# Moving half of a shared feed-forward behind the routed experts, beside the mixing of rows, in an attention and mixture-of-experts layer

**Trace summary.** The page is one execution under the profiler, slowest core; times in us unless marked ns, Lnnn a source line. Parts: engine busy times, 40 slices in busy tenths (PEclk is TensorE's granted clock), DMA queues, the critical chain, the costliest instruction groups (busy, mean ns, idle before and its releaser), DMA issues.

```text
span 3183.9 us, 46654 instructions; the slowest of 8 cores (3100.5 to 3183.9 us)
## 1 busy us (share of the span) xinstructions
PE 2538.5 (80%) x17616; PEld 1677.6 (53%) x17616; DVE 840.2 (26%) x1640; ACT 559.9 (18%) x999; POOL 1097.7 (34%) x1136
## 2 busy tenths in 40 slices
PE   5666667679997199999999999977999999689700
PEld 2433333334443177767777666754777666466500
DVE  3444454522211022212122121211222112112166
ACT  2221313111110022211122111111122111111100
POOL 1000000040002255555555555543555555245011
PEclk9676768589998599999999999999999999999955
DMA  9420204380006929989997999999211189948866
GB/s 214 135 66 8 60 27 74 73 225 27 27 27 118 179 57 178 187 164 174 170 210 126 185 157 178 180 177 181 45 28 28 28 158 187 170 70 140 196 230 247
DMA packets 194678, 407.03 MB, mean 128 GB/s; under 512 B 89968, under 2 KB 90656, under 8 KB 194464
## 3 DMA queue, kind: packets, MB, share of 16 engines
q0 software_dynamic: 157792, 287.82, 52.6%
q1 hardware_dynamic: 36672, 116.24, 10.9%
HBM read 1137.20 MB, written 80.22 MB: 382 GB/s over the span
## 4 chain that ended last, share of the span: by engine, by line
PE 74%; DVE 7%; another core or an unknown queue 7%; DMA 4%; issue 4%; ACT 3%; DVEq 0%; SPq 0%; ACTq 0%; POOL 0%; POOLq 0%
PE b L423 35%; PE b L440 18%; PE b L385 6%; PE b L396 3%; PE b L244 2%; PE b L265 2%; PE b L345 2%; DVE t_st L538 2%; PE b L277 2%; DMA t_fx<-x1d 2%; PE b L310 1%; PE b L314 1%; DMA out<-t_fy 1%; PE b L293 1%
## 5 line engine op out<-in xcount | busy, mean ns | idle before, releaser
L839 POOL DMA_INDIRECT t_wexp<-we,t_idxw x972 | 961.4, 989 | 1144.8 <-PE b L423 453.3
L423 PE MATMUL b<-t_xT,t_wexp 128*128 128x256 bf16 x10368 | 1194.4, 277 | 150.1 <-DVE t_act L750 61.7
L423 PEld LDWEIGHTS b<-t_xT,t_wexp 128*128 128x128 bf16 x10368 | 1021.7, 99 | 318.6 <-issue 183.0
L440 PE MATMUL b<-t_wexp,t_act 128*128 128x512 bf16 x2592 | 567.8, 379 | 22.3 <-DMA t_wexp<-we,t_idxw 22.3
L750 DVE SCALAR_TENSOR_TENSOR t_act<-b,t_bi,t_ga 128x256 bf16<-128x256 f32 x648 | 308.2, 483 | 1036.0 <-ACT t_ga L519 967.9
L519 ACT ACTIVATE t_ga<-b,t_bi 128x256 f32<-128x256 f32 x648 | 301.2, 474 | 1556.2 <-PE b L423 1168.3
L440 PEld LDWEIGHTS b<-t_wexp,t_act 128*128 128x128 bf16 x2592 | 250.6, 98 | 327.9 <-issue 34.2
L385 PE MATMUL b<-t_xn2T,t_ws1b 128*128 128x512 bf16 x1024 | 225.9, 383 | 10.6 <-DVE t_sact L731 10.2
L758 DVE TENSOR_TENSOR t_yb<-b,t_b 128x512 f32<-128x512 f32 x108 | 67.0, 683 | 566.8 <-PE b L440 527.7
L783 POOL DMA_DIRECT2D t_ws1b<-ws x16 | 8.5, 551 | 593.2 <-PE b L265 521.9
L385 PEld LDWEIGHTS b<-t_xn2T,t_ws1b 128*128 128x128 bf16 x1024 | 100.7, 99 | 134.8 <-issue 17.3
(11 more groups left out here) (123 smaller groups left out, 1177.4 us busy)
## 6 DMA issues: line engine op xcount, KB each, us to landing
yg<-t_yb SPq DMA_DIRECT2D x27, 1024.0 KB
t_wexp<-we,t_idxw POOLq DMA_INDIRECT x972
xg<-t_xn2T SPq DMA_DIRECT2D x27, 512.0 KB, 37.4
t_xb<-xg SPq DMA_DIRECT2D x27, 512.0 KB
t_xq<-x SPq DMA_DIRECT2D x4, 2048.0 KB, 17.2
t_watt<-wat POOLq DMA_DIRECT2D x16, 512.0 KB, 47.6
x1d<-t_xq SPq DMA_DIRECT2D x4, 2048.0 KB, 7.3
t_ws1b<-ws POOLq DMA_DIRECT2D x16, 512.0 KB, 12.2
```

Source lines behind the costliest of these rows:

```text
L423: i = t.matmul(bank[u % 3][:, ag * B:(ag + 1) * B], wexp[:, c0:c0 + 128], xT[s % 2][:, j * B:(j + 1) * B], start=(j == 0), stop=(j == NF - 1))
L440: i = t.matmul(bank[4 + 2 * tt + h][:, :], act[:, sc * B + tt * 128:sc * B + (tt + 1) * 128], wexp[:, c0:c0 + 512], start=(sc == 0), stop= ...
L839: g.indirect_dma_start(out=wexp[:, c * 2048:(c + 1) * 2048], out_offset=None, in_=we, in_offset=bass.IndirectOffsetOnAxis(ap=idxw[:, s:s + ...
```

**Old kernel.**

| | before |
|---|---|
| time, median (lowest to highest) | 3233.44 us (3205.05 to 3289.29) |
| the profiled execution's own time | 3185.48 us |
| its span, slowest core (core 5) | 3183.9 us |
| spans of the other cores | 3100.5 to 3179.7 us |
| PE busy | 2538.5 us (80%) |
| DVE, ACT, POOL busy | 840.2, 559.9, 1097.7 us |
| software DMA queue, share of 16 engines | 52.6% |

**Reference program.**

```python
# per core: x is one (2048, 1024) sequence; MODEL_DIM D = 1024, 16 heads, E = 12 experts
x = x + layernorm(attention(layernorm(x)))        # linear attention, then Wo
x = x + layernorm(ffn(layernorm(x)))

def ffn(xf):
    ys = geglu(xf @ Ws1 + bs1) @ Ws2 + bs2        # shared: 1024 -> 2 x 2048 -> 1024, every token
    logits = (xf @ Wr + br) / TAU
    top_val, top_idx = top_k(logits, 2)
    top_w = softmax(top_val)
    h = einsum('nd,edh->enh', xf, We1) + be1      # expert: 1024 -> 2 x 3072 -> 1024, two per token
    yE = einsum('enh,ehd->end', geglu(h), We2) + be2
    yr = einsum('end,ne->nd', yE, w)
    return ys + yr
```

**Change tried.** Quarters 0 and 2 (`EARLY`) of the shared feed-forward stay ahead of the experts; quarters 1 and 3 (`LATE`) run after them. Their transposed rows go to DRAM (`xtd`) and come back into `wexp` in the last block, and the shared weights are loaded a second time, each chunk into the place of an expert chunk that the last block has used. VectorE mixes four tiles between the products of each late up stage, and the four tiles of a late quarter right after their down products, taking the shared result from PSUM. Mixing has three sets of buffers in place of two. A list `PLACE` orders the chunks of `wexp`: the first expert's chunks 0 to 2 load at once, 3 to 6 after the scatter, 7 to 23 one by one behind the up chunks of quarter 2. The first block's up bias is fetched ahead of all weights. The scatter goes tile by tile behind the shared feed-forward's progress, and the prefix counts of the router and the arithmetic on them are laid between the first chunks of quarter 0.

```diff
+EARLY = (0, 2)
+LATE = (1, 3)
+SHARED = EARLY + LATE
+PLACE = [28, 29, 30, 24, 25, 26, 27] + list(range(8, 24)) + list(range(8)) + list(range(31, 36))
...
+    xs = [sb(f"xs{i}", 4 * D, BF16) for i in range(2)]
+    sb("hole", 3 * 2048, BF16)
...
+    def place(c, count=1):
+        return wexp[:, PLACE[c] * 2048:(PLACE[c] + count) * 2048]
+
+    fx = [place(28 + i).bitcast(F32) for i in range(3)]
+    xtL = place(16, 4)
+    sactL = wexp[:, 31 * 2048:35 * 2048]
+    sgaL = wexp[:, 35 * 2048:36 * 2048].bitcast(F32)
+
+    def turn(n):
+        return 16 * (n // 3 + 1)
+
+    def fetched(n):
+        return sum(32 if m // 4 in EARLY else 16 for m in range(n % 3, n + 1, 3))
...
+        def prefix_counts():
+            t.wait_ge(s_rt, 14)
...
+        def shared_up(r, sc):
+            u = NSC * r + sc
+            late = SHARED[r] in LATE
+            if u == 0:
+                t.wait_ge(s_ws1, 16 * NSC)
+            if late:
+                if r == 2:
+                    t.wait_ge(s_wc[sc], 16 * (NB + 1))
+                t.wait_ge(s_xtl, 16)
+            if u >= 2:
+                t.wait_ge(s_sact, u - 1)
+            for ag in range(2):
+                for j in range(NF):
+                    c0 = (PLACE[sc] if late else sc) * 2048 + ag * 1024 + j * 128
+                    x0 = j * 2 * QT + (r - 2) * QT if late else j * T + SHARED[r] * QT
+                    i = t.matmul(bank[2 * (u % 2) + ag][:, :], (wexp if late else ws1b)[:, c0:c0 + 128],
+                                 (xtL if late else xn2T)[:, x0:x0 + QT],
+                                 start=(j == 0), stop=(j == NF - 1))
+            i.then_inc(s_sup, 1)
+
+        def shared_down(r):
+            late = SHARED[r] in LATE
+            t.wait_ge(s_sact, NSC * (r + 1))
+            if not late:
+                t.wait_ge(s_ws2, 16 * NSC // 2)
+            elif r == 2:
+                for k in range(NSC // 2):
+                    t.wait_ge(s_wc[20 + k], 16 * (NB + 1))
+                t.wait_ge(s_ye, 4 * NB)
...
+        for r in range(2):
+            for sc in range(NSC):
+                shared_up(r, sc)
+                if r == 0 and sc == 3:
+                    prefix_counts()
+            shared_down(r)
...
+        for r in range(2, 4):
+            for sc in range(NSC):
+                shared_up(r, sc)
+            shared_down(r)
...
-        a.wait_ge(s_sdn, 8 * NQ)
-        a.wait_ge(s_yshst[0], 8 * NT)
-        a.wait_ge(s_yshst[1], 8 * NT)
         xT_ev(0, 0)
         xT_ev(0, 1)
+        a.wait_ge(s_sdn, 16)
+        a.wait_ge(s_yshst[0], 4 * NT)
+        a.wait_ge(s_yshst[1], 4 * NT)
...
+        a.wait_ge(s_dn, 12 * NB)
+        for r in range(2, 4):
+            for sc in range(NSC):
+                shared_gelu(r, sc)
+                if sc >= 4 and (sc - 4) % 3 == 1:
+                    mix_sqrt(4 * SHARED[r - 2] + (sc - 4) // 3)
+            for i4 in range(4):
+                mix_sqrt(4 * SHARED[r] + i4)
...
-        for n in range(NT):
-            i = n % 2
+        def mix_rows(n):
+            i = n % 3
             y = fy[i][:, :]
-            v.wait_ge(s_ld[i], 32 * (n // 2 + 1))
-            v.wait_ge(s_g[i], 32 * (n // 2 + 1))
+            v.wait_ge(s_ld[i], fetched(n))
+            v.wait_ge(s_g[i], 2 * turn(n))
             v.scalar_tensor_tensor(y, g1[i][:, :], w1[:, n:n + 1], y, ALU.mult, ALU.add).then_inc(s_fa, 1)
             v.wait_ge(s_fa, n + 1)
             v.scalar_tensor_tensor(y, g2[i][:, :], w2[:, n:n + 1], y, ALU.mult, ALU.add).then_inc(s_fb, 1)
+
+        def mix_stats(n):
+            i = n % 3
             v.wait_ge(s_fb, n + 1)
             v.bn_stats(st[:, 12 * i:12 * i + 6], fy[i][:, 0:512])
             v.bn_stats(st[:, 12 * i + 6:12 * i + 12], fy[i][:, 512:1024]).then_inc(s_fst, 1)
             v.wait_ge(s_fst, n + 1)
             v.bn_aggr(mv[:, 2 * i:2 * i + 2], st[:, 12 * i:12 * i + 12]).then_inc(s_fag, 1)
+
+        def mix_out(n):
+            i = n % 3
+            y = fy[i][:, :]
             v.wait_ge(s_fsd, n + 1)
             v.reciprocal(rs[:, i:i + 1], sd[:, i:i + 1]).then_inc(s_frs, 1)
             v.wait_ge(s_frs, n + 1)
             v.tensor_scalar(y, y, mv[:, 2 * i:2 * i + 1], rs[:, i:i + 1], ALU.subtract, ALU.mult).then_inc(s_fn, 1)
             v.wait_ge(s_fn, n + 1)
-            v.tensor_tensor(y, y, fx[i][:, :], ALU.add).then_inc(s_fo, 1)
+            v.tensor_tensor(y, y, fx[i], ALU.add).then_inc(s_fo, 1)
...
+        for r in range(2, 4):
+            for sc in range(NSC):
+                shared_product(r, sc)
+                n = 4 * SHARED[r - 2] + (sc - 4) // 3
+                if sc < 4:
+                    if sc == 0 and r == 3:
+                        mix_out(4 * SHARED[1] - 1)
+                elif (sc - 4) % 3 == 0:
+                    mix_rows(n)
+                elif (sc - 4) % 3 == 1:
+                    mix_stats(n)
+                else:
+                    mix_out(n)
+            for i4 in range(4):
+                n = 4 * SHARED[r] + i4
+                i = n % 3
+                for h in range(2):
+                    v.wait_ge(s_sdn, 8 * r + 2 * i4 + h + 1)
+                    if h == 0:
+                        v.wait_ge(s_out[i], turn(n - 3))
+                    v.tensor_tensor(fy[i][:, h * 512:h * 512 + 512], bank[4 + h][:, :], bs2[:, h * 512:h * 512 + 512],
+                                    ALU.add).then_inc(s_ysh, 1)
+                    if h == 0 and i4 > 0:
+                        mix_out(n - 1)
+                v.wait_ge(s_ysh, 8 * r + 2 * i4 + 2)
+                mix_rows(n)
+                mix_stats(n)
+        mix_out(NT - 1)
...
+                if n < 4:
+                    g.wait_ge(s_sup, 12 + n)
+                elif n < 8:
+                    g.wait_ge(s_sdn, 2 * (n - 3))
+                else:
+                    g.wait_ge(s_sup, NSC + n - 7)
...
+        bias_up(0)
         for s in range(NB):
             for c in range(NCH):
                 if s == 0:
-                    if c == 0:
-                        g.wait_ge(s_sup, NSC * NQ)
-                    elif c == NRC:
-                        g.wait_ge(s_sdn, 8 * NQ)
-                        g.wait_ge(s_yshst[0], 8 * NT)
-                        g.wait_ge(s_yshst[1], 8 * NT)
+                    if c == 3:
                         g.wait_ge(s_scat[0], 16 * 16)
                         g.wait_ge(s_scat[1], 16 * 16)
+                    elif 7 <= c <= 23:
+                        g.wait_ge(s_sup, NSC + min(c - 6, NSC))
+                        if c == 23:
+                            g.wait_ge(s_xts, 16)
+                    elif c == 31:
+                        g.wait_ge(s_sdn, 16)
                 elif c < NRC:
                     g.wait_ge(s_up, NRC * (s - 1) + c + 1)
                 else:
                     g.wait_ge(s_dn, 12 * (s - 1) + c - NRC + 1)
-                g.indirect_dma_start(out=wexp[:, c * 2048:(c + 1) * 2048], out_offset=None, in_=we,
+                g.indirect_dma_start(out=wexp[:, PLACE[c] * 2048:(PLACE[c] + 1) * 2048], out_offset=None, in_=we,
                                      in_offset=bass.IndirectOffsetOnAxis(ap=idxw[:, s:s + 1], axis=0),
                                      element_offset=c * 128 * 2048, bounds_check=last_row,
                                      oob_is_err=False).then_inc(s_wc[c], 16)
             if s == 0:
-                rows(0)
+                g.wait_ge(s_yshst[0], 4 * NT)
+                g.wait_ge(s_yshst[1], 4 * NT)
+                bias_down(0)
             if s + 1 < NB:
                 if s > 0:
                     g.wait_ge(s_ye, 4 * s)
-                rows(s + 1)
-
+                bias_up(s + 1)
+                bias_down(s + 1)
+
+        for c in range(28):
+            if c < NRC:
+                g.wait_ge(s_up, NRC * (NB - 1) + c + 1)
+            else:
+                g.wait_ge(s_dn, 12 * (NB - 1) + c - NRC + 1)
+            if c < 16:
+                cast(place(c), ws1[c], s_wc[c])
+            elif c >= 20:
+                cast(place(c), ws2[c - 20], s_wc[c])
         g.wait_ge(s_yst, 16 * NB)
         for n in range(NT):
-            i = n % 2
-            if n >= 2:
-                g.wait_ge(s_fb, n - 1)
+            i = n % 3
+            if n >= 3:
+                g.wait_ge(s_fb, n - 2)
...
+        s.dma_start(xtd.rearrange("p (j r c) -> p j r c", j=NF, r=2),
+                    xn2T.ap().rearrange("p (j r c) -> p j r c", j=NF, r=4)[:, :, 1::2, :]).then_inc(s_xts, 16)
...
+        s.wait_ge(s_scat[0], 128)
+        s.dma_start(tiles(xs[0]), quarter(xn2d, 2)).then_inc(s_xs[0], 16)
+        for k in range(8):
+            n = 4 * EARLY[k // 4] + k % 4
+            if k == 4:
+                s.wait_ge(s_scat[1], 128)
+                s.dma_start(tiles(xs[1]), quarter(xn2d, 3)).then_inc(s_xs[1], 16)
+                s.wait_ge(s_scat[0], 256)
+                s.wait_ge(s_scat[1], 256)
```

(149 more changed lines are left out.)

99 lines of the change are left out of this document (48 added, 51 removed).

**Predicted.** TensorE was taken to bound the shared feed-forward and experts. Experts ending at 2761 us plus 172, 45, 22 and 15 us gave 3015 us of span; timed runs lie a little higher, so 3045 us, between 2985 and 3115.

**Outcome.** The kernel now needs 5.8% less time.

| | before | after |
|---|---|---|
| time, median (lowest to highest) | 3253.09 us (3205.05 to 3371.97) | 3046.55 us (3030.46 to 3185.76) |
| ratio after to before, 95% interval | | 0.9423 (0.9361 to 0.9485) |
| the profiled execution's own time | 3185.48 us | 3041.32 us |
| its span, slowest core (core 5) | 3183.9 us | 3039.7 us |
| spans of the other cores | 3100.5 to 3179.7 us | 2901.2 to 2991.8 us |

The account below looks back on a forecast made before the run.

Parts of the forecast that it names:

- The products moved away, 172 us: Ahead of the experts: half of the shared products, 172 us, is removed and added again behind them, beside the mixing.
- The step into the experts, 75 us: Ahead of the experts: first gathered rows (14.5 us), a 46.7 us hold and stores of the shared result leave, 75 us.
- The early load of the first expert: At the experts' start: the first expert's weights now arrive during quarter 2; no size of its own.
- The hold behind the queued weights, 45 us: After the experts: first mixed row's gathers queue behind 24 shared-weight chunks; VectorE holds the next products, 45 us of stall.
- Late down stages and last row, 22 + 15 us: At the end: mixing, additions and gathers outlast late down products, 22 us; the last tile's normalisation and store add 15 us.
- The other side: Experts' start and after: holds only move, nothing overlaps behind queued weights, 63 us exposed; about 3290 us, 0.02 to slower.

**Why the prediction was right.**

It forecast 3045 us; 3046.55 was measured, and the kernel is 5.8% faster (ratio 0.9423, 0.9361 to 0.9485). The main cause: half of the shared products, 172 us, left the place ahead of the experts, where they stood alone on the path, and came back behind them, beside a mixing of rows of about 180 us that uses VectorE and the transfers. On the slowest core the experts ended 244 us earlier, and the part behind them grew by only 100 us, from 176 to 276: that is the 144 us of the result. Of the 244 us, 172 are the products and 72 are, net, waits at the step into the experts. Moving the products with nothing else changed was not tried; what the other parts bring is told below.

**The number.** That it came within 2 us is in part luck. The sum behind it gave a span of 3015 us; the span is 3039.7 us. The sum was 25 us short, 22 of them in the stretch behind the experts (254 us added up: 172 of products, a hold of 45, 22 in the late down stages, 15 for the last row; 276 measured), and 30 us had been added because timed runs lay above the profiled one; the measured median lies only 7 us above the span. The two misses nearly cancel.

**The products moved away, 172 us.** Right ahead of the experts. Behind them the late half shows as 118.9 + 60.9 = 180 us of busy time, 8 more; part of it ran at a lower clock, behind a standstill (granted 0.81 on average from 2840 to 2860 us).

**The step into the experts, 75 us.** The forecast added up the first gathered rows (14.5), a hold of 46.7 us read as the first block's bias behind 36 weight chunks, and the stores of the shared result, some 14. The size was right. The first block ended 261 us earlier on the slowest core, 89 us beyond the 172, and TensorE's waits of before, up to the end of that block (1172.3 us), name them:

```profile
PE b L423 <- DVE t_act L750: 40.7, 1, 40.7
...
PE b L244 <- DMA t_xb<-xg: 25.1, 1, 25.1
...
PE b L396 <- DVE t_ysh L741: 15.2, 2, 11.3
...
PE b L365 <- DVE t_w L660: 7.6, 1, 7.6
```

These are the bias, the first gathered rows, the stores and the router's prefix counts, 88.6 us together; in the changed kernel only 4.3 us for `t_act` are left of them. With only the first block's small bias transfer issued ahead of the 36 chunks, the 40.7 us fell to 0.2 us, and on seven cores the block ended 48 to 68 us earlier, so the largest piece is shown by a run; the other three are read from the waits. Of the 89 us, 17 were gone again by the end of the last block (244 in place of 261), in the experts' down products, whose waits for weight chunks grew (before, then after):

```profile
PE b L440 <- DMA t_wexp<-we,t_idxw: 22.3, 25, 1.6
```

```profile
PE b L487 <- DMA t_wexp<-we,t_idxw: 38.9, 38, 2.1
```

So 72 us stayed, and the experts ended at 2764 us where 2761 was forecast. Why these waits grew is not shown; between two executions of nearly the same program this instant moved by up to 26 us.

**The early load of the first expert.** The forecast gave it no price of its own. With it undone, the first block ended 11 us later on the slowest core and the last block 1 us later; the kernel took 3044 us, where the change took 3030 to 3047. A gain in the time is not shown.

**The hold behind the queued weights, 45 us.** Right in its mechanism, 10 us short: 54.6 us on the slowest core, 64.5 on core 4, 17 to 25 on the six others. With the second load of the shared weights cut to a sixteenth, no hold by VectorE over 5.5 us was left, and the stretch behind the experts took 216 to 221 us on all cores. That the place in the queue decides, and not only how full the DMA engines are, is seen from two transfers of the same instant: a row of `x1d` by SyncE's queue took 13.8 us, the gathers on the queue of the weights 62 us. The Trainium skill, DMA: Bandwidth & Descriptors, section "Two DMAs through the same engine are not ordered", says that within one queue of one DMA engine descriptors start in order. The trace agrees: the seventh of the 24 chunks of shared weights ended a wait of TensorE at 2784.45 us, the 17 behind it take an estimated 54 us at the 3.2 us a chunk of the kernel before, and the gathers, issued last, were in at 2839 us. No run put the gathers ahead of the chunks or on another queue.

**Late down stages and last row, 22 + 15 us.** Right in size, less so in place. In a late down stage the mixing steps from one tile to the next in 8.3 us, the next time in 8.5 (two starts of the same operation on VectorE):

```profile
2907.39 1.28 DVE L848 SCALAR_TENSOR_TENSOR t_fy<-t_g,t_w,t_fy 128x1024 f32<-128x1024 f32 x1 [0.24 <-DVE t_fy L890]
...
2915.66 1.28 DVE L848 SCALAR_TENSOR_TENSOR t_fy<-t_g,t_w,t_fy 128x1024 f32<-128x1024 f32 x1 [0.24 <-DVE t_fy L890]
```

8.2 us had been added up (6.8 of mixing, 1.4 of additions), against 7.2 of products. The 22 us were put on the down stages alone; TensorE waited 14.9 us there and 12.7 us more in the up stages, 27.6 together. Its last product ends at 3025.1 us, 14.6 us ahead of the end.

```profile
3018.05 7.07 PE L436 MATMUL b<-t_wexp 128*128 128x512 bf16 x32 [1.66 <-DVE t_fy L890]
```

**What the forecast did not see.** The mixing itself became shorter, by its third set of buffers. Put into the kernel before alone, the set took 17 to 24 us off the last stretch, out of the waits for `x1d`. Together with the bias it brought 71 us on the average core, of 188 for the whole change. The other 117 us need the products moved, or what was laid around them. Of the single parts among those, the scatter's pace and the early prefix counts were not tried alone; TensorE's whole wait for the prefix counts was 7.6 us before.

**What the moved half costs now.** With the mixing alone and three sets of buffers the stretch behind the experts takes 153.5 to 162.5 us; with the late half in it, 235 to 284. So the half that cost 172 us ahead of the experts costs 73 to 124 us behind them: 55 to 68 us beside the mixing, and 17 to 65 us of hold. The matmuls themselves are the smaller part. With 688 of the late half's 768 left out, which takes 140 of its 180 us of busy time away, the stretch was only 23 to 32 us shorter. The rest lies on VectorE, which has 33 us of products and additions more to do on the slowest core, and waits for ScalarE in the same program order.

**The other side.** The forecast's strongest way to a slower kernel, holds that only move and no overlap at all, did not come: the hold is there, but the products overlap.

**What to carry to other kernels.**

Lay matrix products that stand alone beside a tail that waits on VectorE and the transfers. Do not price the pair by the sum, nor by the longer chain alone: here 180 us of products and about 158 us of mixing took 217 to 221 us together, because VectorE works for both. Then look at what small transfer stands behind bulk in the same queue, and who waits for it in program order: a bias behind 36 chunks cost 39 to 66 us, a gather behind 24 chunks 55 to 65 us on two cores, and those two were the slowest. And when a forecast hits, compare its terms with the trace before trusting it: this one was 25 us short in one place and 23 us long in another.

**What the runs showed of the hardware.**

- In the changed kernel, while GpSimd issued weight loads one behind the other (from 766.66 us on), ScalarE of core 5 stood still for 15.9 us between two activations, past the end of their products, and TensorE 11.5 us behind it:

```profile
785.81 0.69 ACT L550 ACTIVATE t_sga<-b,t_cf 128x512 f32<-128x512 f32 x1 [15.93 <-remote]
```

  The trace names no instruction of this core as what ended the wait. Such waits of ScalarE in the shared feed-forward stand in the traces of cores 4 to 7 alone, and never on cores 0 to 3. Cores 4 to 7 have them, 11 to 42 us in total a core, in all eight kernels that were traced but one. In kernels without the early load they fall while GpSimd scatters rows (TensorE waited 18.1 us until 718 us in the kernel with three sets, whose weight loads begin at 1005 us). The one kernel without any is the changed one with its early load undone: there the scatter is spread out and no weight load runs beside these products. So they go with bursts of indirect transfers, on one die. The cause stays open.

- A switch from Gelu to Sqrt beside the late products costs ScalarE a table load of 1.28 us, and the way back to Gelu another: 10 and 9 loads behind the experts, two a tile in the up stages. The Trainium skill, ScalarE: Activation LUTs, section "What ACT_TABLE_LOAD costs", has about 1283 ns for the load, and the trace agrees with that.

```profile
2902.45 1.28 ACT L585 ACT_TABLE_LOAD   x1 [16.82 <-DVE t_mv L858]
2903.74 0.29 ACT L585 ACTIVATE t_sd<-t_mv,t_cf 128x1 f32<-128x1 f32 x1
```

- TensorE's granted clock fell while it was held. In these two stretches of the hold it was idle and the granted clock read 0.50, the lower of its two levels (1.2 GHz of 2.4); in the next, with work again, 0.81 on average:

```profile
2800.00:2820.00 20.00, 0.00 (x0) 0.00 (x0) 0.00 (x0) 0.00 (x0) 0.00 (x0) 0.50 1.06 226
2820.00:2840.00 20.00, 0.00 (x0) 0.00 (x0) 0.85 (x1) 0.00 (x0) 0.00 (x0) 0.50 1.05 264
2840.00:2860.00 20.00, 16.54 (x64) 6.78 (x64) 11.84 (x17) 8.21 (x10) 3.75 (x4) 0.81 0.61 210
```
